# Router statistics and scores made in the stage that sums x: a four-layer graph network with expert layers

## The chip, the cores and the metric

One core of one Trainium2 chip runs the whole network in one launch. The metric is the device time of that launch in microseconds (us). Engines are named as in the profile: PE (matmul) with PEld (its weight loads), DVE (VectorE), ACT (ScalarE), POOL (GpSimd) and SP (which here only issues DMAs).

## The reference

There are 3125 nodes with 256 features and 50,000 edges. Four layers follow one another; each is a graph step and an expert step, both added to x:

```
x = x + gnn_l(layernorm(x))      # l = 0 attention, 1 sigmoid gate, 2 degree norm, 3 MLP and GCN
x = x + ffn_l(layernorm(x))      # route each node to 1 or 2 of 8 experts
```

An expert step takes the normalised rows `xn`, makes router scores `xn @ gate + bias` (8 per node), picks the best one (layer 0) or two experts, and adds the weighted outputs of their two-layer networks. In layer 2 the expert step has a layernorm of its own with gain and shift (`gamma`, `beta`), so there the rows are normalised twice before the scores.

## The kernel before

Nodes lie in T = 25 tiles of 128. The kernel is a row of stages (`Phase`), each with its own SBUF tiles, PSUM banks and semaphores; between two stages all engines meet. Per layer: project features, sum over edges, route, run the experts.

**Summing over edges.** In layers 1 to 3 `aggregate()` multiplies features with a dense 3200 x 3200 edge matrix. It goes over the destination nodes in two passes, q = 0 for tiles 0 to 12 and q = 1 for tiles 13 to 24. Each pass takes 25 source blocks (five groups g of five, k = 0 to 4; five block buffers, three slots for what DVE and ACT prepare from a block), which PE accumulates in all eight PSUM banks, 16 matmuls a block (L1071 in layer 1, L1051 in layers 2 and 3). Before PE can use a block, layer 1 needs a sigmoid (ACT, L1141) and a product (DVE, L1215), layers 2 and 3 a cast (ACT, L1150) and a three-instruction split of the features (DVE, L1223 to L1226). After a pass ACT and DVE copy the sums to SBUF (L1113, L1170), PE transposes them tile by tile (L1089), and DVE adds them to x (L1193). All adds of a pass wait for all its transposes (`tiled`, one increment for the pass), and PE's first block of q = 1 waits for all adds (`x_made`, L1036). Half of x is loaded in each pass (L1017) and stored after its adds (L993). Layer 0 has its own stage, `edge_attention()`; it ends with four pieces of tiles, each a multiply (L1626) and an add to x (L1628), and four stores (L1363).

**Routing.** `route()` is the next stage. It loads x again from HBM (L246, five DMAs), then the gate weights (L1933, L1934; in layer 2 gain and shift too), then issues the load of the experts' second weights (L2156, L2157: 8 MB and 1 MB in layers 0 and 1, half the weights in layers 2 and 3). DVE makes the row statistics (`bn_stats`, L202, one for each tile; ten small instructions on [128, 25], and a square root on ACT, L241) and normalises tile by tile (L2005). In layer 2 it does all that twice, then gain and shift in groups of five tiles (L2016, L2017). For each tile PE transposes two halves (L1958, three PSUM buffers by turns), ACT copies them to SBUF (L1984), and PE multiplies with the gate weights (L1947). When all 25 tiles are scored DVE adds the bias (L2021), and the choice of experts begins (L2025 in layer 0, L2034 else). xn is stored to HBM (L1941), from which the expert stage gathers rows by POOL (L2216).

Each engine runs its own instructions in program order, so an instruction that waits holds back all behind it on that engine.

Of the kernel before, what the change touches and what calls it, by code (L numbers as in the profile page):

```python
# [16 lines left out]
U = 5  # L17
# [14 lines left out]
B4 = 4  # L32

# [55 lines left out]
class Kernel:  # L89
    def __init__(self, nc, inp, out):  # L90
# [37 lines left out]
        self.a2 = sb("a2", [P, T])  # L128
        nb = 56
# [783 lines left out]
def aggregate(K, layer, passes, matrix, M, feat_cols, weigh=None, scale=None):  # L913
# [9 lines left out]
    attention, sigmoid = weigh == "attention", weigh == "sigmoid"  # L923
    WMAX = 13 * P
    with Phase(nc, f"agg{layer}") as ph:
# [7 lines left out]
        if weigh:  # L933
            wgt = ph.sb("wgt", [P, 3, 2 if attention else 1, WMAX])
        if attention:
            low = ph.sb("low", [P, 3, 2, WMAX])
            rows = ph.sb("rows", [P, 2, 2, 2, WMAX])
            a_low = ph.sb("a_low", [P, HEADS, T])
            den = ph.sb("den", [P, 13, 2])
            part = ph.sb("part", [P, 13, 2, HD])  # L940
        if sigmoid:
            rows = ph.sb("rows", [P, 2, 1, WMAX])
        xw = 2 * HD if attention else D
        sums = ph.sb("sums", [M, 2, WMAX])
        x = ph.sb("x", [P, 2, 13, xw])
        ps = [ph.ps(f"p{i}") for i in range(8)]
        block_in = [ph.sem(f"block_in{k}") for k in range(U)]
        rows_in = [ph.sem(f"rows_in{i}") for i in range(2)]
        x_in, stored = ph.sem("x_in"), ph.sem("stored")
        half_used = ph.sem("half_used")  # L950
        used, copied, tiled, x_made, rows_used = (ph.sem(n) for n in ("used", "copied", "tiled", "x_made", "rows_used"))
        exp_made, max_made, w_made, step = (ph.sem(n) for n in ("exp_made", "max_made", "w_made", "step"))
        NW = 2 if attention else 1
        per_bank = 3 if attention else 2
        row_dmas = 4 if attention else 1 if sigmoid else 0

        def geometry(q):

            first, count, chunks = RANGES[passes[q][0]]
# [6 lines left out]
        def x_rows(q):  # L966
            first, count, _ = geometry(q)
            v = tiles_of(K.xres[0:NP, :])[:, first:first + count, :]
            return v[:, :, passes[q][1] * xw:(passes[q][1] + 1) * xw] if attention else v

        with nc.Block() as block:

            @block.sync
            def _(e):
                def load_rows(q):

                    first, count, _ = geometry(q)
                    span = slice(first * P, (first + count) * P)
                    if q > 1:

                        e.wait_ge(rows_used, q - 1)
                    if attention:
                        hp = passes[q][1]
                        for i in range(2):
                            for v in range(2):
                                e.dma_start(rows[:, q % 2, v, i, 0:count * P], bcast(K.rows_bm[v * HEADS + 2 * hp + i, span], P)).then_inc(rows_in[q % 2], 16)
                    if sigmoid:
                        e.dma_start(rows[:, q % 2, 0, 0:count * P], bcast(K.row_a1[0, span], P)).then_inc(rows_in[q % 2], 16)

                def store_x(q):  # L990

                    e.wait_ge(x_made, q + 1)
                    e.dma_start(x_rows(q), x[:, q % 2, 0:geometry(q)[1], :]).then_inc(stored, 16)  # L993

                load_rows(0)
                for q in range(len(passes)):
# [13 lines left out]


                    if q > 1:

                        e.wait_ge(stored, 16 * (q - 1))
# [3 lines left out]
                    if q + 1 < len(passes):  # L1018
                        load_rows(q + 1)
# [3 lines left out]
                if len(passes) > 1:  # L1023
                    e.wait_ge(stored, 16 * (len(passes) - 1))
                store_x(len(passes) - 1)
                e.wait_ge(stored, 16 * len(passes))

            @block.tensor
            def _(e):
                if not weigh:  # L1030
                    exact = e.value_load(K.exact[0:1, 0:1], min_val=0, max_val=1)
                for q in range(len(passes)):
                    first, count, chunks = geometry(q)
                    if q > 0:

                        e.wait_ge(x_made, q)  # L1036
# [19 lines left out]
                    def body(g):  # L1056
                        for k in range(U):
# [3 lines left out]
                            if not weigh:  # L1061
                                e.wait_ge(counts_made, q * T + t + 1)
                                e.wait_ge(split, 3 * (q * T + t) + 3)
                            for i in range(2):
                                if weigh and i < NW:
                                    e.wait_ge(w_made, NW * (q * T + t) + i + 1)
                                c0 = 0
                                for c in range(4):
                                    n = chunks[c]
                                    rhs = wgt[:, s, i % NW, c0:c0 + n] if weigh else block_sb[:, k, c0:c0 + n]  # L1070
# [3 lines left out]
                                if attention and i == 0:  # L1074
                                    ins.then_inc(half_used, 1)
# [10 lines left out]
                    for j in range(count):  # L1086
                        b, o = j // per_bank, (j % per_bank) * 2 * M
# [4 lines left out]
            def turns_behind(e, q, block_of, evacuate):  # L1092


                def body(g):
                    for k in range(U):
                        block_of(q * T + g * U + k, g, k)
                        if q > 0 and k == 0 and isinstance(g, int) and g == 0:
                            evacuate(q - 1)
                turns(e, body)  # L1100
                if q == len(passes) - 1:
                    evacuate(q)

            @block.scalar
            def _(e):
                def evacuate(q):

                    e.wait_ge(used, T * (q + 1))
                    if q > 0:
                        e.wait_ge(tiled, q)  # L1110
# [5 lines left out]
                if attention:  # L1116
                    e.wait_ge(max_made, 1)
                for q in range(len(passes)):
                    first, count, chunks = geometry(q)
                    n = count * P  # L1120
                    if weigh:
                        e.wait_ge(rows_in[q % 2], 16 * row_dmas * (q // 2 + 1))

                        def block_of(i, g, k):
                            t, s = g * U + k, SLOT[k]
                            late = not (isinstance(i, int) and i < 3)
                            if late and not attention:

                                e.wait_ge(used, i - BACK[k] + 1)
                            if attention:  # L1130
                                hp = passes[q][1]
                                for a in range(2):
                                    if late:

                                        e.wait_ge(used if a else half_used, i - BACK[k] + 1)


                                    e.activation(wgt[:, s, a, 0:n], rows[:, q % 2, 0, a, 0:n], ACT.Exp, bias=K.a_src[:, 2 * hp + a, bass.ds(t, 1)]).then_inc(exp_made, 1)
                                    e.activation(low[:, s, a, 0:n], rows[:, q % 2, 1, a, 0:n], ACT.Exp, bias=a_low[:, 2 * hp + a, bass.ds(t, 1)]).then_inc(exp_made, 1)
                            else:  # L1140
# [1311 lines left out]
```

## Time and profile before

| | us |
|---|---|
| three runs | 4080.05, 4085.65, 4087.54 |
| median | 4085.65 |
| the profiled execution | 4084.3 |
| its span | 4082.6 |
| PE busy | 2931.4 (72%) |
| DVE busy | 2071.3 (51%) |
| ACT busy | 1090.6 (27%) |
| POOL busy | 923.5 (23%) |

The span is what lies between the first and the last instruction of the profiled execution. The busy shares are averages over stages of quite different kinds, so the rows further down are taken from single stages. In the profile PEclk is the clock that TensorE was granted, as a share of 2.4 GHz (0.50 is 1.2 GHz), and "idle before <-X" names what ended an engine's wait.

### The profile page before, as it was taken

Reading aid. Unit: us, or ns where it says so; the run is one execution under the profiler, and the core shown is the slowest. Engines: PE = TensorE matmul, PEld = TensorE weight load, DVE = VectorE, ACT = ScalarE, POOL = GpSimd, SP = SyncE. Lnnn points to the kernel's source line nnn. Section 1 sums busy time; section 2 is a strip of 40 time slices with the busy share of each in tenths; the row PEclk is TensorE's granted clock in tenths of the full one; section 3 lists DMA queues with packets and bytes.
Section 4 is the critical chain, followed back from the end, with each engine's and each line's share of the span. In section 5 each row is a group of like instructions: output and inputs, shape, how many; then the busy total and the mean of one; then the engine's idle time right before and its main releaser. Section 6 shows DMA issues by size and latency. Waiting matters only on the chain. (4 is left out here: it accounts for less than half of the span.)

```text
span 4082.6 us, 61112 instructions
## 1 busy us (share of the span) xinstructions
PE 2931.4 (72%) x15652; PEld 2347.6 (58%) x15653; DVE 2071.3 (51%) x4274; ACT 1090.6 (27%) x2524; POOL 923.5 (23%) x704
## 2 busy tenths in 40 slices
PE   3466655636777757975899599995956995895895
PEld 2133333325666646972455489994855883695784
DVE  6799989975655454448333511114355223434322
ACT  1033344422333112320222123332421222241221
POOL 0000000008767611320000033330000662000463
PEclk9798778757888767999899599997976997996998
DMA  2432333334444354642654466654862773694576
GB/s 74 164 110 97 126 132 129 129 121 110 103 95 99 83 185 157 181 120 74 226 183 135 173 201 182 182 155 145 316 230 70 186 187 96 246 317 149 146 189 192
DMA packets 371405, 632.25 MB, mean 155 GB/s; under 512 B 68308, under 2 KB 300696, under 8 KB 353656
## 3 DMA queue, kind: packets, MB, share of 16 engines
q1 hardware_dynamic: 281240, 534.14, 38.1%
q0 software_dynamic: 73216, 88.13, 11.4%
q10 hardware_dynamic: 16800, 8.20, 0.9%
q8 instruction: 68, 1.11, 0.1%
q14 instruction: 81, 0.66, 0.1%
HBM read 465.75 MB, written 167.39 MB: 155 GB/s over the span
## 5 line engine op out<-in xcount | busy, mean ns | idle before, releaser
L2294 ACT ACTIVATE blk_hidT<-blk_h,blk_w 128x128 f32<-128x128 f32 x1152 | 328.4, 368 | 866.6 <-PE blk_h L2252 866.6
L2252 PE MATMUL blk_h<-blk_xT,blk_w 128*128 128x128 f32 x4608 | 554.6, 277 | 0.0
L2252 PEld LDWEIGHTS blk_h<-blk_xT,blk_w 128*128 128x128 f32 x4608 | 536.9, 194 | 1.0
L2262 PE MATMUL blk_y<-ffn_w,blk_hidT 128*128 x2304 | 530.2, 380 | 0.0
L2216 POOL DMA_INDIRECT blk_xg<-xn,gidx x200 | 196.4, 982 | 1468.7 <-POOLq L67 1275.4
L769 PE MATMUL cnt_acc<-cnt_hot_cell,cnt_hot_src 125*128 x1216 | 293.6, 397 | 255.8 <-DVE cnt_hot_cell L876 254.7
L2262 PEld LDWEIGHTS blk_y<-ffn_w,blk_hidT 128*128 128x128 f32 x2304 | 423.2, 191 | 49.3 <-issue 0.7
L2327 DVE TENSOR_TENSOR blk_y<-blk_y,ffn_b 128x256 f32<-128x256 f32 x200 | 84.9, 424 | 720.5 <-PE blk_y L2262 714.1
L2227 POOL DMA_INDIRECT xres<-blk_y,sidx x200 | 316.9, 1585 | 580.6 <-DVE blk_y L2330 396.7
L1382 POOL DMA_INDIRECT att_got<-feat,att_index x272 | 387.3, 1424 | 159.6 <-issue 83.9
L769 PEld LDWEIGHTS cnt_acc<-cnt_hot_cell,cnt_hot_src 125*128 x1216 | 133.1, 109 | 411.0 <-issue 365.0
L853 DVE CUSTOM_DVE_ANT_0 cnt_junk<-cnt_a_row,cnt_gone 128x3200 bf16<-128x3200 f32 x100 | 347.7, 3483 | 17.5 <-ACT cnt_gone L794 10.8
L1421 PE MATMUL att_ag<-att_msg,att_hot 125*128 125x260 f32 x720 | 251.2, 509 | 102.4 <-DVE att_hot L1605 52.8
L1051 PE MATMUL agg_p<-agg_counts,agg_upper 128*128 128x416 f32 (+1 forms) x800 | 279.8, 350 | 38.2 <-ACT agg_counts L1150 27.0
L1071 PE MATMUL agg_p<-agg_wgt,agg_feat 128*128 128x384 f32 (+1 forms) x800 | 274.0, 507 | 19.5 <-DVE agg_wgt L1215 15.0
L1051 PE MATMUL agg_p<-agg_counts,agg_lower 128*128 128x416 f32 (+1 forms) x800 | 277.7, 347 | 0.0
L1421 PEld LDWEIGHTS att_ag<-att_msg,att_hot 125*128 125x128 f32 x720 | 172.6, 251 | 150.6 <-issue 85.3
L876 DVE TENSOR_SCALAR cnt_hot_cell<-cnt_cells,cnt_offset,edges_key 125x800 f16 x608 | 254.5, 480 | 0.0
L1071 PEld LDWEIGHTS agg_p<-agg_wgt,agg_feat 128*128 128x128 f32 x800 | 154.4, 193 | 138.5 <-issue 43.4
L821 ACT COPY cnt_strip<-cnt_acc 128x400 f32<-128x400 f32 x200 | 88.7, 495 | 506.5 <-PE cnt_acc L774 506.4
L1150 ACT CAST agg_counts<-agg_block 128x1664 fp32r<-128x1664 f32 (+1 forms) x100 | 151.5, 1536 | 219.0 <-PE agg_p L1051 118.0
L1215 DVE TENSOR_TENSOR agg_wgt<-agg_wgt,agg_block 128x1664 f32<-128x1664 f32 (+1 forms) x50 | 90.5, 1824 | 184.4 <-ACT agg_wgt L1141 170.8
(375 smaller groups left out, 3950.1 us busy)
## 6 DMA issues: line engine op xcount, KB each, us to landing
blk_w<-in_L_w1b SPq DMA_DIRECT2D x88, 1028.0 KB
blk_w<-in_L_w1b SPq DMA_DIRECT2D x112, 514.0 KB
agg_block<-adj SPq DMA_DIRECT2D x50, 832.0 KB, 4.4
adj<-cnt_strip SPq DMA_DIRECT2D x25, 1600.0 KB, 7.1
adjT<-cnt_counts SPq DMA_DIRECT2D x25, 1600.0 KB, 10.5
agg_block<-adj SPq DMA_DIRECT2D x50, 768.0 KB, 4.1
agg_block<-adjT SPq DMA_DIRECT2D x25, 832.0 KB, 4.3
agg_feat<-feat SPq DMA_DIRECT2D x150, 128.0 KB, 4.4
```

The costliest lines, as they stand in the source:

```text
L769: ins = e.matmul(acc[i % 2][h][:, 0:HALF], hot_src[:, at, n, :].rearrange("p a d -> p (a d)"), hot_cell[:, at, n, h * HALF:(h + 1) * HALF] ...
L853: e.tensor_tensor_reduce(junk[:, h % 2, :], a_row[:, h, :], gone[:], 1.0, -FAR, ALU.subtract, ALU.max, top_j[:, k, h:h + 1]).then_inc(top_ ...
L876: ins = e.tensor_scalar(hot_cell[:, into, n, :].rearrange("p a d -> p (a d)"), cells[:], offset[:, bass.ds(w, 1)], K.key[:, bass.ds(t + n, ...
L1051: ins = e.matmul(ps[4 * i + c][0:M, 0:n], part_[:, s, i * M:(i + 1) * M], counts[:, s, c0:c0 + n], start=isinstance(t, int) and t == 0 and ...
L1071: ins = e.matmul(ps[4 * i + c][0:M, 0:n], feat[:, k, i * M:(i + 1) * M], rhs, start=isinstance(t, int) and t == 0, stop=isinstance(t, int) ...
L1382: e.indirect_dma_start(got[:, k, i, :], None, K.feat, bass.IndirectOffsetOnAxis(ap=index[:, k, i:i + 1], axis=0)).then_inc(gathered[k], 16)
L1421: ins = e.matmul(ag[k][:, 0:FW], hot[:, k, i, :], msg[:, k, i, :], start=i == 0, stop=False)
L2216: e.indirect_dma_start(xg[:, b % B4, :], None, K.xn, bass.IndirectOffsetOnAxis(ap=K.gidx[:, b:b + 1], axis=0)).then_inc(gathered[b % B4], 16)
L2227: e.indirect_dma_start(K.xres, bass.IndirectOffsetOnAxis(ap=K.sidx[:, b:b + 1], axis=0), y[:, b % B4, :], None, bounds_check=bound, oob_is ...
L2252: ins = e.matmul(h_ps[s][c // 4][:, (c % 4) * 128:(c % 4 + 1) * 128], w1[:, s4, h * F + c * 128:h * F + (c + 1) * 128], xT[:, s, h, :], st ...
L2262: ins = e.matmul(y_ps[s][:, 0:D], hidT[:, s, c, :], w2[:, bass.ds(x_, 1), c, :].rearrange("p a f -> p (a f)"), start=c == 0, stop=c == FC - 1)
L2294: e.activation(hidT[:, s, c, :], h_ps[s][c // 4][:, (c % 4) * 128:(c % 4 + 1) * 128], func, bias=w1[:, s4, H * F + c:H * F + c + 1]).then_ ...
```

## The change

Statistics, normalising, transposes and scores leave `route()` and are done where x is still in SBUF. A tile `K.lg` that outlives the stages carries the scores; `route()` begins from it. No arithmetic is dropped.

- `aggregate()`: both halves of x are loaded in q = 0, behind the first five blocks, with the gate weights (and in layer 2 gain and shift) after them. `tiled` counts PSUM banks (two tiles), so an add waits for its own bank alone. DVE makes the first half's statistics in q = 1, after block 1; it finishes the root and normalises that half between the blocks of the last group, in layer 2 with the second round and gain and shift in the same group. The second half follows after q = 1.
- After the transposes of q = 1, PE goes over the tiles in 13 pairs. A pair's four transposes share one PSUM bank and wait for ACT's copy of the pair before; the scores of pair p-1 stand behind the transposes of pair p. The copy is one instruction for 512 columns.
- SP issues the stores of x and xn of the first half after the last block's loads, the others at the end, and waits for all four.
- `edge_attention()`: the four pieces are taken in two halves; after each half come its statistics, root and normalising (into `acc`), with the same pair loop on PE.
- Layer 2's gain and shift become two instructions a tile, with the second round's mean and root folded in.
- `route()` loads no x and no gate weights; its first DMA is the weight load. Its root, transposes, copies and xn store are gone.

```diff
 # aggregate(), SP
-                    if q > 0:
-                        store_x(q - 1)
-                    e.dma_start(x[:, q % 2, 0:count, :], x_rows(q)).then_inc(x_in, 16)
+                    if q == 0:
+                        for i in range(2):
+                            e.dma_start(rows_of(x, i), rows_of(tiles_of(K.xres[0:NP, :]), i)).then_inc(x_in[i], 16)
+                        load_rows(1)
+                        e.dma_start(gw[:], K.inp[f"L{layer}_gate"]).then_inc(w_in, 16)
...
 # aggregate(), PE
-                    ins.then_inc(tiled, 1)
+                        if j % 2 == 1 or j == count - 1:
+                            ins.then_inc(tiled, 1)
+                def score(p):
+                    e.wait_ge(xT_made, p + 1)
+                    for n, t in enumerate(PAIRS[p]):
+                        for h in range(H):
+                            ins = e.matmul(lg_ps[0:P, t * E:(t + 1) * E], xT[:, p % 2, (n * H + h) * P:(n * H + h + 1) * P], gw[:, h, :], start=h == 0, stop=h == H - 1)
+                    ins.then_inc(scored, 1)
+                for p, of in enumerate(PAIRS):
+                    e.wait_ge(xn_made, of[-1] + 1)
+                    if p >= 1:
+                        e.wait_ge(xT_made, p)
+                    for n, t in enumerate(of):
+                        for h in range(H):
+                            ins = e.transpose(xT_ps[:, (n * H + h) * P:(n * H + h + 1) * P], xn[:, t, h * 128:(h + 1) * 128], K.ident[0:P, 0:P])
+                    ins.then_inc(turned, 1)
+                    if p >= 1:
+                        score(p - 1)
+                score(len(PAIRS) - 1)
 # aggregate(), DVE; between(g, k) runs after block (g, k) of q = 1
+                    if (g, k) == (0, 0):
+                        evacuate(0)
+                    if (g, k) == (0, 1):
+                        stats(0, x)
+                    if (g, k) == (G - 1, 0):
...
+                        finish_root(0, 0)
+                        normalise(FIRST_T[:7])
+                    if (g, k) == (G - 1, 1):
+                        normalise(FIRST_T[7:])
+                        if pre:
+                            stats(0, xn)
+                    if pre and (g, k) == (G - 1, 3):
+                        finish_root(0, 1)
+                        gains(FIRST_T[:6])
+                    if pre and (g, k) == (G - 1, 4):
+                        gains(FIRST_T[6:])
...
+                evacuate(1)
+                stats(1, x)
+                finish_root(1, 0)
+                normalise(REST_T)
+                if pre:
+                    stats(1, xn)
+                    finish_root(1, 1)
+                    gains(REST_T)
+                e.wait_ge(scored, len(PAIRS))
+                link(e.tensor_tensor(K.lg[:], lg_ps[0:P, 0:T * E]...
 # route()
-                load_x(e, K, x, x_in)
...
                 w_load(e)
-                e.wait_ge(xn_made, T)
-                e.dma_start(tiles_of(K.xn), x[:]).then_inc(stored, 16)
-                e.wait_ge(stored, 16)
```

## Rows read from the trace of the kernel before

**Rows 1.** Waits of DVE, whole span: engine, line, releaser: total us, times, longest.
```profile
DVE route_lg L2021 <- PE route_lg_ps L1947: 84.7, 4, 22.5
DVE route_st L202 <- DMA route_x<-xres: 42.3, 7, 10.8
```

**Rows 2.** Timeline, end of layer 0's attention to its experts: start, us, engine, line.
```profile
1475.66 2.02 DVE L1626 TENSOR_TENSOR att_acc<-att_acc,att_rden 128x1792 f32<-128x1792 f32 x1
...
1499.29 8.75 DVE L202 BATCH_NORM_STATS2 route_st<-route_x 128x6 f32<-128x256 f32 x25 [9.17 <-DMA route_x<-xres]
...
1508.08 0.20 DVE L205 TENSOR_TENSOR route_mean<-route_st 128x25 f32<-128x25 f32 x1
...
1510.69 2.67 DVE L2005 TENSOR_SCALAR route_x<-route_x,route_mean,route_rstd 128x256 f32<-128x256 f32 x8
...
1541.75 0.36 DVE L2025 TENSOR_REDUCE route_best<-route_lg 128x25 f32<-128x200 f32 x1
...
1571.06 0.82 DVE L2302 MEMSET blk_fill<- 128x256 f32 x3 [1.15 <-PEq L67]
```

**Rows 3.** Timeline of the route loop in layer 1: one tile's copy and the next.
```profile
2279.41 0.37 ACT L1984 COPY route_xT<-route_xTp 128x256 f32<-128x256 f32 x1 [0.80 <-PE route_xTp L1958]
...
2280.58 0.37 ACT L1984 COPY route_xT<-route_xTp 128x256 f32<-128x256 f32 x1 [0.80 <-PE route_xTp L1958]
```

**Rows 4.** Windows: stretch, length, busy by engine, then PEclk, DMA share, GB/s.
```profile
1500.00:1535.00 35.00, 23.72 (x120) 23.35 (x120) 18.05 (x62) 7.67 (x21) 0.00 (x0) 0.50 1.02 401
1535.00:1541.00 6.00, 6.00 (x33) 6.00 (x31) 0.00 (x0) 2.71 (x6) 0.00 (x0) 0.50 0.41 146
...
2850.00:2860.00 10.00, 10.00 (x55) 9.92 (x54) 1.84 (x6) 3.37 (x4) 0.00 (x0) 1.00 1.05 403
...
2926.90:2931.40 4.50, 4.45 (x24) 4.05 (x24) 0.00 (x0) 0.53 (x1) 0.00 (x0) 0.62 0.04 17
...
2936.90:2941.50 4.60, 4.58 (x14) 4.60 (x15) 1.41 (x5) 0.00 (x0) 0.00 (x0) 0.50 0.91 315
2941.50:3008.60 67.10, 67.10 (x387) 66.84 (x386) 20.01 (x66) 32.07 (x22) 0.00 (x0) 1.00 0.86 302
...
3609.20:3612.30 3.10, 3.06 (x26) 2.81 (x26) 0.01 (x1) 2.33 (x2) 0.00 (x0) 1.00 0.55 210
```

**Rows 5.** Timeline of layer 1: between the passes, the end of q = 1, routing's choice.
```profile
2101.55 4.73 PE L1089 MATMUL agg_p<-ident,agg_sums 128*128 128x128 f32 x26 [2.18 <-DVE agg_sums L1170]
2106.31 4.40 DVE L1193 SCALAR_TENSOR_TENSOR agg_x<-agg_p,agg_x 128x256 f32<-128x256 f32 x13 [4.82 <-PE agg_p L1089]
...
2110.76 9.42 PE L1071 MATMUL agg_p<-agg_wgt,agg_feat 128*128 128x384 f32 x21 [4.49 <-DVE agg_x L1193]
...
2242.45 1.95 DVE L1170 COPY agg_sums<-agg_p 128x384 f32<-128x384 f32 x4 [12.04 <-PE agg_p L1071]
...
2306.03 0.36 DVE L2034 TENSOR_REDUCE route_top<-route_lg 128x25 f32<-128x200 f32 x1
```

**Rows 6.** Timeline of layer 2: block 5 of q = 0, between the passes, end of q = 1, choice.
```profile
2860.05 0.30 DVE L1223 TENSOR_SCALAR agg_top<-agg_feat 128x256 int32<-128x256 int32 x1 [5.35 <-DMA agg_feat<-feat]
...
2931.44 5.18 DVE L1193 SCALAR_TENSOR_TENSOR agg_x<-agg_p,norm,agg_x 128x256 f32<-128x256 f32 x13 [6.39 <-PE agg_p L1089]
...
2936.91 0.66 PE L1051 MATMUL agg_p<-agg_counts,agg_upper 128*128 128x384 f32 x1 [5.51 <-DVE agg_top L1223]
...
3008.70 1.95 DVE L1170 COPY agg_sums<-agg_p 128x384 f32<-128x384 f32 x4 [6.93 <-PE agg_p L1051]
...
3101.80 0.36 DVE L2034 TENSOR_REDUCE route_top<-route_lg 128x25 f32<-128x200 f32 x1
```

**Rows 7.** Timeline of layer 3: q = 1's start and end, routing's choice.
```profile
3617.76 0.66 PE L1051 MATMUL agg_p<-agg_counts,agg_upper 128*128 128x384 f32 x1 [5.51 <-DVE agg_top L1223]
...
3691.24 4.17 PE L1089 MATMUL agg_p<-ident,agg_sums 128*128 128x128 f32 x24 [2.04 <-DVE agg_sums L1170]
...
3753.83 0.36 DVE L2034 TENSOR_REDUCE route_top<-route_lg 128x25 f32<-128x200 f32 x1
```

More of the change, by code:

```diff
@@ L922, in aggregate @@
     F32R = mybir.dt.float32r
-    attention, sigmoid = weigh == "attention", weigh == "sigmoid"
+    E = EXPERTS
+    sigmoid = weigh == "sigmoid"
+    pre = layer == 2
     WMAX = 13 * P
@@ L957, in geometry @@
+        nw = 2 + (2 if pre else 0)
+        rounds = 2 if pre else 1
+        WIDE = [RANGES[passes[q][0]] for q in range(2)]
+        PAIRS = []
+        for first, count, _ in WIDE:
+            PAIRS += [list(range(t, min(t + 2, first + count))) for t in range(first, first + count, 2)]
+        FIRST = (WIDE[0][1] + 1) // 2
         def geometry(q):
-            first, count, chunks = RANGES[passes[q][0]]
+            first, count, chunks = WIDE[q]
             if weigh:
@@ L964, in geometry, with rows_of @@
             return first, count, [2 * (pairs // 4 + (c < pairs % 4)) for c in range(4)]
[L966 removed]
+        def rows_of(v, q):
             first, count, _ = geometry(q)
[L968 to L969 removed]
+            return v[:, first:first + count, :]
         with nc.Block() as block:
@@ L1022, in _ @@
                     body(G - 1)
[L1023 to L1026, printed above, removed]
+                    if q == 1:
+                        store_x(0)
+                        store_xn(0)
+                store_x(1)
+                store_xn(1)
+                e.wait_ge(stored, 16 * 4)
             @block.tensor
@@ L1031, in _ @@
                     exact = e.value_load(K.exact[0:1, 0:1], min_val=0, max_val=1)
-                for q in range(len(passes)):
+                for q in range(2):
                     first, count, chunks = geometry(q)
                     if q > 0:
-                        e.wait_ge(x_made, q)
+                        e.wait_ge(x_made, first)
                     def split_body(g):
@@ L1114, in evacuate, with root, pair @@
                         c0 += w
-                if attention:
-                    e.wait_ge(max_made, 1)
-                for q in range(len(passes)):
+                def root(q, i):
+                    first, count, _ = geometry(q)
+                    e.wait_ge(asked, rounds * q + i + 1)
+                    e.activation(sq[:, first:first + count], rstd[:, first:first + count], ACT.Sqrt).then_inc(given, 1)
+                def pair(p):
+                    e.wait_ge(turned, p + 1)
+                    if p >= 2:
+                        e.wait_ge(scored, p - 1)
+                    n = len(PAIRS[p]) * H * P
+                    e.copy(xT[:, p % 2, 0:n], xT_ps[:, 0:n]).then_inc(xT_made, 1)
@@ L1119, in _ @@
+                for q in range(2):
                     first, count, chunks = geometry(q)
-                    n = count * P
+                    n = sum(chunks)
                     if weigh:
[L1122 to L1140, printed above, removed]
-                                e.activation(wgt[:, s, 0, 0:n], rows[:, q % 2, 0, 0:n], ACT.Sigmoid, bias=K.a2[:, bass.ds(t, 1)]).then_inc(exp_made, 1)
-                    else:
-                        n = sum(chunks)
-                        def block_of(i, g, k):
@@ new lines, in body @@
+                            if q == 1 and isinstance(g, int):
+                                if (g, k) == (0, 0):
+                                    evacuate(0)
+                                if (g, k) == (G - 1, 0):
+                                    root(0, 0)
+                                if pre and (g, k) == (G - 1, 2):
+                                    root(0, 1)
+                    turns(e, body)
+                evacuate(1)
+                for p in range(3):
+                    pair(p)
@@ L1157, in _ @@
+                root(1, 0)
+                for p in range(3, FIRST):
+                    pair(p)
+                if pre:
+                    root(1, 1)
+                for p in range(FIRST, len(PAIRS)):
+                    pair(p)
             @block.vector
@@ new lines, in evacuate @@
+                    e.wait_ge(x_in[q], 16)
+                    for j in range(count):
+                        if j % 2 == 0:
+                            e.wait_ge(tiled, (j // 2) + 1 + (0 if q == 0 else (WIDE[0][1] + 1) // 2))
+                        v = ps[j // 2][0:P, (j % 2) * D:(j % 2 + 1) * D]
+                        e.scalar_tensor_tensor(out=x[:, first + j, :], in0=v, scalar=1.0 if scale is None else scale[:, first + j:first + j + 1], in1=x[:, first + j, :],
+                                               op0=ALU.mult, op1=ALU.add).then_inc(x_made, 1)
@@ L1230 @@
+                link.settle()
 CH = 4
```

405 lines of the change are left out of this document (224 added, 181 removed).

## The prediction

> **What bounds the kernel now.** I read the list of waits first, then the timeline from the end of each summing stage to the choice of experts, then windows of clock and DMA share. The waits show DVE idle for 84.7 us in front of four instructions, the bias add of each layer, and for 42.3 us on loads of x that the stage before had just stored [rows 1]. The timelines show why: from the last piece of layer 0's attention to the choice of experts the engines work one after another, DVE on statistics (8.75 us for 25 tiles), then PE on transposes and scores [rows 2]. The route loop advances one tile in 1.17 us [rows 3], with PE busy for all of 6.00 us at a granted clock of 0.50 [rows 4]. It is bound by PE, at 25 x 1.17 = 29.3 us a layer. Between the passes PE stands still while 13 adds run, 4.49 us in layer 1 and 5.51 us in layers 2 and 3 [rows 5 to 7], and the next pass begins at clock 0.50 [rows 4]. All these stretches lie on the path, since nothing of the next stage runs beside them.
>
> **The change part by part.** Prices from rows: bn_stats 8.75/25 = 0.35 us a tile; small instructions and root 1510.69 - 1508.08 = 2.6, of which about 1.1 lie before the root; normalising 0.33 a tile (2.67 for eight) [rows 2]; an add 4.40/13 = 0.34, with layer 2's scale 5.18/13 = 0.40 [rows 5, 6]; a stage change 1.15 [rows 2].
>
> *Layer 0.* The first half's multiply and add, four instructions, start at 1475.66 and take 2 x 2.02 + 2 x 1.75 (six sevenths of it), to 1483.2. Statistics of 13 tiles (4.6), root (2.6) and normalising (4.2) end at 1494.7. The other two pieces (7.0), 12 statistics (4.2), and root (2.6) end at 1508.5. PE does 13 tiles from 1491 to about 1507, hidden under this, then waits; from 1509.2 it does the scores of the last pair (0.7), 12 tiles x 1.17 = 14.1, and the last score (0.95): 1524.9. The bias add (0.4) and a stage change bring the choice to 1526.4, against 1541.75 [rows 2]. **-15.4 us.** What is late next is still PE's loop, only half of it. The square root's table load goes to ACT while that waits for DVE, and costs nothing. SP's six stores end before 1526.
>
> *Layer 1.* Between the passes 26 transposes (4.73) and 13 adds (4.40) now run beside each other, an add one bank behind: 0.8 + 4.40 + 0.1 = 5.3 instead of 2110.76 - 2101.55 = 9.2 [rows 5]: -3.8. PE then idles about half a microsecond and keeps its clock, where it lost half of 4.6 us [rows 4]: -2.2 (0 to -2.3). The first half's statistics and normalising stand between blocks of 131.7/25 = 5.3 us [rows 5], which PE sets, and DVE has slots for two blocks' lead: 5.7 us of statistics and 7.4 of root and normalising in two blocks hide in it. ACT changes its table twice there, under the same cover; without it two changes of some 1 to 2 us each. After q = 1, T0 = 2242.45: copies 2.0, transposes 4.73 x 24/26 = 4.4, then 25 tiles x 1.17 = 29.3, last score 0.95, bias 0.4, stage change with the first memset 1.35: choice at T0 + 38.4. Beside PE's first 13 tiles (to T0 + 21.6) DVE does adds, statistics, root and normalising of the rest (from T0 + 2.8: 4.1 + 4.2 + 2.6 + 3.9, to T0 + 17.6), which is in time. Before it was 2306.03 - 2242.45 = 63.6 [rows 5]: -25.2. Gone are the store of x, a stage change, the load, and the whole of DVE's part. **-31.2 us.**
>
> *Layer 2.* (a) At the start, the second half of x (1.54 MB) and four small loads (gain and shift 0.26 MB) are queued on SP ahead of block 5. DMA is full there, share 1.05 at 403 GB/s [rows 4], so block 5 lands (1.54 + 0.26)/0.403 = 4.5 us later. PE's slack for it is about 1: its split starts at 2860.05, the cast takes 1.6, and PE's 80 matmuls before it end near 2862 (14 by 2850, 55 per 10 us). +3.5 (bounds 0, if the queue lets blocks pass, and +9, twice that). (b) Between the passes: from 2926.95 to 2936.91 = 10.0 before [rows 4, 6]; now 0.8 + 5.18 = 6.0: -4.0; clock -2.1; but 13 statistics and seven small ones (4.6 + 1.1) in front of the split of block 2 end about 1.9 later than PE wants it at full clock: -4.2 in all. (c) In the last group DVE gets 21.2 us more: root and 7 normalisings 3.5; 6 and second statistics 7.7; root and 6 tiles of gain and shift (12 x 0.34) 5.2; 7 tiles 4.8, partly after the pass; a block lasts 67.1/24.2 = 2.77 and a split 20.01/22 = 0.91 [rows 4]. With three slots a split can lead PE by two blocks: the splits of blocks 21 to 24 end 5.4, 14.0, 15.0 and 21.1 us after block 18, PE wants them at 5.5, 8.3, 11.1 and 13.8. The stalls sum to 21.1 - 13.8 = 7.3, and at most 2.2 more if the clock falls in the stall: +9 (bounds +5, +15). (d) After q = 1, T0 = 3008.70 on the old schedule: the copies end 2.0 late at 4.0, since DVE is still at the last 7 tiles; adds 0.4 + 4.8 (9.2), statistics 4.2, root 3.1, normalising 3.9, statistics 4.2, root 2.6, first pair's gain and shift 1.4: T0 + 28.6. PE has by then done the first half. Then 0.7 + 14.1 + 0.95 + 0.4 + 1.35 = 17.5: T0 + 46.1 against 93.1 [rows 6]: -47.0. **-38.7 us.**
>
> *Layer 3.* Start +3.5 as in layer 2 (1.54 MB alone, but less slack). Between the passes 3.06 + 5.51 = 8.6 becomes 0.5 + 5.2 = 5.7, the clock's 1.4 and the stalled statistics cancel: -2.5. Last group, 13 normalisings and a root: +1. Tail: T0 = 3689.23, two before the transposes' start [rows 7]: 2.0 + 4.2 + 29.3 + 0.95 + 0.4 + 1.35 = 38.2 against 64.6: -26.4. **-24.4 us.**
>
> Two things carry all of this and the trace of before does not have them. The pair loop's cost: its work is the same as that of 25 tiles, but one PSUM bank serves all pairs, so a pair's transposes wait for ACT's copy of 512 columns (0.37 is for 256 [rows 3], so at most 0.74, and some 0.25 for the two hand-overs). PE has the scores of the pair before as cover, more than half of 2.34 us. I take it as hidden; with no cover a pair costs 1.0 more. Its clock: 0.50, as the route loop had; at 1.00 PE halves and the chain of transposes, copy and hand-overs would set about 1.7 us a pair.
>
> The sum is -15.4 - 31.2 - 38.7 - 24.4 = -109.7 us, on the profiled execution's 4084.3 (span 4082.6 and 1.7 around it), which is 1.4 under the median of three runs: **3975 us**, about -2.7%. A difference under 0.2% (8 us) would not be told from none.
>
> On the clock between the passes the rows disagree: layer 3's 26 transposes ran at 1.00, layer 2's 24 at 0.62 [rows 4]. The Trainium skill, "TensorE: Matmul & The Clock Gate", Part 4: PE-mode transpose, says that transposes do not bring the full clock, as they do not count as work in the same way. Layer 3's row speaks against that for a stretch that follows matmuls; the route loop's 0.50 agrees. By the rule q = 1 would start at the low clock again, and the sum would be some 2.5 us less.
>
> **The rivals.**
> *The weight load becomes the end of the stage.* In layers 0 and 1 some 9.4 MB are loaded from routing's start. Before, they ran beside the loop, 1500 to 1535 at 401 GB/s [rows 4]. Now the whole rest of routing is 1571.06 - 1541.75 = 29.3 us, and 9.4/0.401 = 23.4. It hides with 6 us to spare in layer 0. At 300 GB/s it would take 31 us, and each of the two layers would give back 2, with the first experts' weights queued behind it for perhaps 5 more: 3989. For it: the load's head start is gone. Against: the row's rate, with stores beside it.
> *The pair chain is not covered.* 13 x 1.0 us in layers 1 and 3 and 6 x 1.0 in 0 and 2: +38, 4013. For it: one bank where there were three. Against: the loop's PE time.
> *The pair loop runs at the full clock* since it now comes straight after matmuls: 0.64 us a pair, 12.5 pairs in layers 1 and 3 and 6 in 0 and 2: -24, 3951. Against: transposes lower the clock in layer 2's row.
> *Slower than before.* With DVE's work between the blocks, PE works in bursts, and q = 1 stays at clock 0.50. Place: the 25 blocks of each second pass. Price: they last about 131.6 us in layer 1 and 71.7 in layers 2 and 3 (2110.76 to 2242.4; 2936.91 to 3008.6 [rows 5, 6]), and at half clock twice that, +275: 4250. It decides against the change once more than 40% of these passes (110/275) runs at 0.50. Against it: after an idle of 5.51 us the clock was back after 4.6 us of the same matmuls, and stayed at 1.00 for 67 us [rows 4]; the new stalls are in two groups of five.
> *The change gives nothing*, because x or xn comes from HBM late. Nothing waits for the new stores but the stage's end, 10 us after them in my schedule.
>
> **How the numbers follow.** The forecast, with its own range 3955 to 3995 from the bounds of (a), (c) and the clock: 0.57. Full clock 0.13, uncovered chain 0.13, weights 0.09, slower 0.04, nothing 0.02, and 0.02 for gains under the forecast by other ways. The range 3940 to 4015 takes in the first four cases. Faster 0.94, within 0.2% 0.02, slower 0.04.
>
> **What would show it.** Right: the wait of the bias add falls from 84.7 us to under 45 in sum; the loads of x in routing are gone; the route stage is about 29 us in layer 0; PE's pairs follow each other every 2.3 to 2.4 us at PEclk 0.50; between the passes PE waits less than 2.5 us; in layer 2 PE stands still some 7 us in the last group, and block 5 of q = 0 is waited for 3 to 4 us. Wrong: a pair over 3 us; the expert stage waiting for its second weights; PEclk 0.50 over more than a few microseconds of q = 1. The prediction fails outright if layers 1 to 3 together give under 60 us.

## The result, and the profile after

The changed kernel takes 3984.17 us (median of four runs, 3982.68 to 3986.18) against 4086.6 beside it: a ratio of 0.9758, with a 95% interval of 0.9747 to 0.9769. The forecast was 3975, in a range of 3940 to 4015. The profiled execution has a span of 3980.9 us, 101.7 less than before; 109.7 were forecast.

DVE's waits, as in [rows 1]: the bias add now stands once in attention and three times in the summing stages.

```profile
DVE lg L1313 <- PE agg_p L1100: 46.0, 3, 18.8
...
DVE lg L1799 <- PE att_lk L1577: 12.9, 1, 12.9
```

84.7 us have become 58.9, and the 42.3 us for loads of x in routing are gone. The forecast's "under 45 in sum" was too low, and its own schedule says so: by that, DVE is done at T0 + 17.6 in layer 1 and PE's last score at T0 + 36.7, a wait of 19 us, with as much in layer 3 and 16 in layer 0 (1508.5 to 1524.9), over 50 us before layer 2 is counted. The stages shrank as forecast all the same: DVE's work has moved out of their ends, and what is left there is more waiting.

The timeline of layer 0 [rows 2] after the change:

```profile
1484.36 4.34 DVE L1769 BATCH_NORM_STATS2 att_st<-att_x 128x6 f32<-128x256 f32 x13
...
1502.36 4.02 DVE L1769 BATCH_NORM_STATS2 att_st<-att_x 128x6 f32<-128x256 f32 x12
...
1509.57 1.11 PE L1587 MATMUL att_lk<-ident,att_acc 128*128 128x128 f32 x4 [1.28 <-DVE att_acc L1796]
...
1525.68 0.37 DVE L1799 TENSOR_TENSOR lg<-att_lk,att_gb 128x200 f32<-128x200 f32 x1 [12.93 <-PE att_lk L1577]
...
1527.84 0.36 DVE L2132 TENSOR_REDUCE route_best<-lg 128x25 f32<-128x200 f32 x1
```

The first half's pairs run under DVE's second half, and PE then waits 1.28 us for that. The next table has the stages, by the start of the rows that bound them (layer 0: from the reciprocal ahead of the pieces to the choice; elsewhere first block, copies of the sums after either pass, choice). What lies between the end of the second pass and the choice is called a layer's tail below. The four rows that bound layer 2's stages after the change:

```profile
2796.18 0.29 DVE L1296 TENSOR_SCALAR agg_top<-agg_feat 128x256 int32<-128x256 int32 x1 [9.56 <-DMA agg_feat<-feat]
...
2884.80 2.08 DVE L1189 COPY agg_sums<-agg_p 128x416 f32<-128x416 f32 x4 [2.01 <-PE agg_p L1056]
...
2977.09 1.94 DVE L1189 COPY agg_sums<-agg_p 128x384 f32<-128x384 f32 x4
...
3021.26 0.36 DVE L2141 TENSOR_REDUCE route_top<-lg 128x25 f32<-128x200 f32 x1
```

| stage, us | before | after | change | forecast |
|---|---|---|---|---|
| layer 0, end of attention to choice | 66.91 | 51.87 | -15.0 | -15.4 |
| layer 1, end of first pass to end of second | 143.04 | 138.35 | -4.7 | -6.0 |
| layer 1, end of second pass to choice | 63.58 | 37.78 | -25.8 | -25.2 |
| layer 2, first pass | 79.06 | 88.62 | +9.6 | +3.5 |
| layer 2, end of first pass to end of second | 85.73 | 92.29 | +6.6 | +6.8 |
| layer 2, end of second pass to choice | 93.10 | 44.17 | -48.9 | -49.0 |
| layer 3, first pass | 79.63 | 86.68 | +7.1 | +3.5 |
| layer 3, end of first pass to end of second | 82.17 | 80.49 | -1.7 | -1.5 |
| layer 3, end of second pass to choice | 64.60 | 38.03 | -26.6 | -26.4 |

(Layer 2's 2.0 us of late copies, which the forecast had in the tail, stand in the second pass here.) These sum to -99.4; the rest of the 101.7 lies between these stages (layer 1's first pass is there), in differences of one or two microseconds whose causes are open. The shortfall is almost all in two rows, the first passes of layers 2 and 3: +16.7 instead of +7.0.

What the first pass of layer 2 looks like: SP's issues, ACT's first instruction for block 5, then windows of clock and DMA share.

```profile
2795.96 8.10 SPq L1016 DMA_DIRECT2D agg_x<-xres  x2
...
2804.10 6.17 SPq L1018 DMA_DIRECT2D agg_gw<-in_L_gate  x1
...
2812.10 0.34 SPq L1011 DMA_DIRECT2D agg_block<-adj  x1
```

```profile
2819.59 1.58 ACT L1157 CAST agg_counts<-agg_block 128x1664 fp32r<-128x1664 f32 x1 [11.60 <-DMA agg_feat<-feat]
```

```profile
2811.00:2816.00 5.00, 4.48 (x24) 4.09 (x22) 0.00 (x0) 0.00 (x0) 0.00 (x0) 1.00 1.11 355
2816.00:2822.00 6.00, 0.69 (x2) 0.68 (x3) 0.92 (x3) 1.58 (x1) 0.00 (x0) 0.82 1.02 404
2822.00:2830.00 8.00, 8.00 (x33) 7.75 (x32) 2.77 (x9) 4.75 (x3) 0.00 (x0) 0.71 0.89 325
```

SP is held for 14 us in its issues, while DMA runs at full share throughout; block 5's load goes out at 2812 and can be used at 2819.59, 21.7 us after PE's first matmul (2797.86); before it was 14.5 (2845.58 to 2860.05 [rows 6]). PE stands still 5.8 us (the middle window holds most of it, with 0.69 of 6.00 us busy), and then runs at a lowered clock (0.71 over 8 us).

The tail of layer 3 holds a second surprise. ACT and PE of its pair loop, and then windows of it:

```profile
3619.47 0.58 ACT L1138 COPY agg_xT<-agg_p 128x512 f32<-128x512 f32 x1 [3.69 <-PE agg_p L1110]
...
3620.86 0.58 ACT L1138 COPY agg_xT<-agg_p 128x512 f32<-128x512 f32 x1 [0.81 <-PE agg_p L1110]
...
3626.71 0.21 ACT L1131 ACTIVATE agg_sq<-agg_rstd 128x12 f32<-128x12 f32 x1 [3.86 <-DVEq L1218]
...
3627.54 1.09 PE L1110 MATMUL agg_p<-ident,agg_xn 128*128 128x128 f32 x4 [3.13 <-ACT agg_xT L1138]
...
3637.45 0.58 ACT L1138 COPY agg_xT<-agg_p 128x512 f32<-128x512 f32 x1 [1.27 <-PE agg_p L1110]
...
3639.90 0.58 ACT L1138 COPY agg_xT<-agg_p 128x512 f32<-128x512 f32 x1 [1.87 <-PE agg_p L1110]
```

```profile
3619.00:3622.00 3.00, 2.23 (x20) 1.99 (x19) 3.00 (x9) 1.17 (x2) 0.00 (x0) 1.00 0.00 0
...
3628.00:3650.00 22.00, 21.89 (x108) 21.82 (x107) 3.98 (x13) 5.05 (x9) 0.00 (x0) 0.50 0.21 73
```

The first pairs follow each other in 1.39 us at clock 1.00. Then ACT waits 3.86 us for DVE at the second half's square root, which stands behind the third copy in its program, and PE waits 3.13 us with it. After that a pair takes 2.45 us at clock 0.50.

### The profile page after: what moved, and what is told of

Read it like the earlier page. It is cut to its first block and busy times, and to the rows that moved or that the text cites. A ratio compares the mean times of both kernels' runs of the same rounds, so it can differ in the third digit from the quotient of the medians.

```text
span 3980.9 us, 61040 instructions
## 1 busy us (share of the span) xinstructions
PE 2940.1 (74%) x15652; PEld 2353.9 (59%) x15653; DVE 2075.6 (52%) x4349; ACT 1085.5 (27%) x2483; POOL 925.1 (23%) x704
## 5 line engine op out<-in xcount | busy, mean ns | idle before, releaser
L771 PE MATMUL cnt_acc<-cnt_hot_cell,cnt_hot_src 125*128 x1216 | 302.1, 407 | 249.5 <-DVE cnt_hot_cell L878 248.3
L1056 PEld LDWEIGHTS agg_p<-agg_counts,agg_upper 128*128 128x128 f32 x800 | 156.3, 195 | 52.1 <-issue 39.8
```

What stands on the lines that cost most here:

```text
L771: ins = e.matmul(acc[i % 2][h][:, 0:HALF], hot_src[:, at, n, :].rearrange("p a d -> p (a d)"), hot_cell[:, at, n, h * HALF:(h + 1) * HALF] ...
L1056: ins = e.matmul(ps[4 * i + c][0:M, 0:n], part_[:, s, i * M:(i + 1) * M], counts[:, s, c0:c0 + n], start=isinstance(t, int) and t == 0 and ...
```

## The experiments

All are compared with the changed kernel by the stages of the table above, and by ratio to the kernel before on the same chip.

**Up-front loads.** x1_late:

```diff
+                    e.dma_start(rows_of(x, q), rows_of(tiles_of(K.xres[0:NP, :]), q)).then_inc(x_in[q], 16)
                     if q == 0:
-                        for i in range(2):
-                            e.dma_start(rows_of(x, i), rows_of(tiles_of(K.xres[0:NP, :]), i)).then_inc(x_in[i], 16)
                         load_rows(1)
+                    else:
                         e.dma_start(gw[:], K.inp[f"L{layer}_gate"]).then_inc(w_in, 16)
...
```

> The load of x's second half and of the gate weights, gain and shift goes back to the second pass, behind its first five blocks; the first half stays in the first pass. Theory A (the up-front loads cost what the trace of the changed kernel shows: PE idle 5.8 us before block 5 in layer 2 and 4.2 in layer 3, and after that a restart at clock 0.50 that costs about 2.3 each): first passes shorten by 7 to 10 us in layer 2 and 6 to 7 in layer 3, 14 to 16 us in all against the changed kernel, ratio to the kernel before about 0.972. Theory B (only the bytes of 1.8 MB count and the clock does not): 3.5 us in each, 7 in all, ratio about 0.974. If the loads only move their cost into the second pass: no gain.

Measured: 3967.34 us, ratio 0.9725 (0.971 to 0.9739). The first passes take 80.91 us in layer 2 (-7.7) and 80.20 in layer 3 (-6.5), 14.2 together; the second passes do not get longer (90.64 and 80.47). PE's wait at block 5 of layer 2 and the eight microseconds after it:

```profile
2811.32 0.45 PE L1056 MATMUL agg_p<-agg_counts,agg_upper 128*128 128x416 f32 x1 [0.25 <-ACT agg_counts L1157]
```

```profile
2811.20:2819.20 8.00, 7.88 (x41) 7.79 (x42) 2.76 (x9) 4.76 (x3) 0.00 (x0) 1.00 1.02 403
```

The wait of 5.8 us is 0.25, the clock stays at 1.00, and 41 matmuls fit where there were 33. Theory A.

gates_late leaves both halves of x in the first pass, with `if q == 0:` around them, and moves only the small loads.

> Only the four small loads (gate weights, bias, gain, shift: 0.27 MB, in layer 3 12 KB) go to the second pass; both halves of x stay in the first. In the trace of the changed kernel SP's issue of the gate weights takes 6.2 us in layer 2 and 5.1 in layer 3. Theory A (SP is held there by a queue that is full of x's rows, so the next issue would be held instead): block 5 comes 0 to 1 us earlier, total gain 0 to 2 us. Theory B (the small load itself, 32 bytes a row, holds SP and the queue): block 5 comes 5 to 6 us earlier in both layers, the waits of PE go, 10 to 14 us gained.

Measured: 3978.18 us, ratio 0.9739 (0.9724 to 0.9755), whose interval overlaps that of the changed kernel. The stages are sharper: 86.83 us in layer 2 (-1.8) and 86.48 in layer 3 (-0.2). SP's issues in layer 2:

```profile
2798.97 8.19 SPq L1016 DMA_DIRECT2D agg_x<-xres  x2
2807.53 5.03 SPq L1011 DMA_DIRECT2D agg_block<-adj  x1
```

With the gate weights gone, block 5's own issue is held for 5.03 us. The hold goes with x's rows ahead in the queue and not with the small load behind them: theory A.

**DVE work between the blocks.** spread unrolls DVE's and ACT's second pass and hands out the same instructions in small pieces:

```diff
-                    if (g, k) == (0, 1):
-                        stats(0, x)
...
+                    b = g * U + k
+                    if 1 <= b <= 4:
+                        rows_stats(FIRST_T[cut[b - 1]:cut[b]], x)
+                    if b == 7:
+                        finish_root(0, 0)
...
+                    if pre and 18 <= b <= 23:
+                        gains(FIRST_T[2 * (b - 18) + 1:2 * (b - 18) + 3])
```

> The first half's statistics, normalising, second statistics and gain and shift are cut into pieces of at most four tiles and put between the blocks 1 to 23 of the second pass, where they stood in two groups of five. Theory A (DVE work that is longer than a block's slack stalls PE, and the same work in small pieces hides): in layer 2 the second pass falls from 82.2 us to 71 to 74 and PE's waits for the feature split (6.2 us) vanish; layer 3 falls by 1 to 2 us, layer 1 not at all; 9 to 13 us in all. Theory B (the stalls come from the transfers of that stretch, DMA share 0.99): no change beyond 2 us.

Measured: 3971.86 us, ratio 0.9731 (0.9718 to 0.9744). From the end of the first pass to that of the second: layer 2 80.57 us (-11.7), layer 3 78.22 (-2.3), layer 1 137.20 (-1.1); the last is no effect of the edit, since x1_late, gates_late and two_banks show 137.4 to 137.6 without it. PE's waits for the lower half of the split, which had been this in the changed kernel

```profile
PE agg_p L1056 <- DVE agg_lower L1299: 8.0, 4, 5.4
```

are gone. Theory A for layer 2, whose tail is 1.1 us longer with it (45.26); layer 3's 2.3 us are of the size of the scatter that the later kernels show there (78.1 to 80.1 with the same pieces).

**The pair loop's PSUM bank.** two_banks:

```diff
-                    if p >= 1:
-                        e.wait_ge(xT_made, p)
+                    if p == 1:
+                        e.wait_ge(x_made, WIDE[1][0] + 2)
+                    if p >= 2:
+                        e.wait_ge(xT_made, p - 1)
...
-   ins = e.transpose(xT_ps[:, ...
+   ins = e.transpose((xT_ps, ps[0])[p % 2][:, ...
```

> Odd pairs are transposed into a second PSUM bank (one that held sums and is free by then), so a pair's transposes wait for the copy of the pair before the last, not of the last. Theory A (the pair loop is bound by PE at 1.2 GHz; the one bank is covered by the scores): a pair falls from 2.455 us at most to 2.35, 1.4 us in layers 1 and 3 and 0.7 in layers 0 and 2, 0 to 4 us in all. Theory B (the hand-overs of the one bank cost a microsecond a pair): 13 us in layers 1 and 3 and 6 in layers 0 and 2, about 38 in all. Granted clock in the loop stays 0.50 by A.

Measured: 3976.93 us, ratio 0.9745 (0.973 to 0.976), within the intervals no different. Tails: layer 1 36.24 (-1.5), layer 3 36.97 (-1.1), layer 2 44.43 (+0.3), layer 0 51.62 (-0.25). The 38 us of theory B did not come, so the one bank is covered. Theory A's pair of 2.35 us did not come either: at the half clock a pair still takes 2.45 us with two banks, copy to copy in layer 3.

```profile
3635.14 0.59 ACT L1140 COPY agg_xT<-agg_p 128x512 f32<-128x512 f32 x1 [1.87 <-PE agg_p L1112]
3637.60 0.59 ACT L1140 COPY agg_xT<-agg_p 128x512 f32<-128x512 f32 x1 [1.87 <-PE agg_p L1112]
```

**Two undone parts.** adds_wait lets the first add of a pass wait for all its transposes again (`if j == 0: e.wait_ge(tiled, 7)`, and 13 in the second pass).

> One part undone: the adds to x wait again for all transposes of their pass, everything else as in the changed kernel. Theory A (adds beside transposes are worth what the prediction said): from the end of the first pass to the end of the second +3.9 us in layer 1, +4.0 in layer 2, +2.9 in layer 3; after the second pass +4 in layer 2, where DVE is on the path, and 0 in layers 1 and 3, where PE's pair loop is: 12 to 16 us in all. Theory B (the second pass waits for its transfers, DMA share 0.99 in layer 2, so an earlier start is lost again): 4 us in layer 1 alone.

Measured: 4003.07 us, ratio 0.9804 (0.9788 to 0.9821). To the end of the second pass: +3.5, +3.1 and +4.2 us in layers 1, 2 and 3, close to A. Behind it +3.1, +4.6 and +3.6, where A had 0, 4 and 0: the later adds make the second half's root late, and ACT, and PE behind it, wait there; in layer 3 the transposes of the sums also ran at a lower clock (4.28 us, not 2.84). How much of the 3.6 each has is left open. In all that is 22 us by the stages, where A had 12 to 16.

first_late moves all DVE work on the first half behind the second pass (`between` keeps only the copies of the sums and the adds).

> In layers 1 to 3 the first half's statistics, normalising, gain and shift come after the second pass, ahead of the second half's; no more DVE work stands between blocks. Theory A (after the second pass PE's pair loop is the path, and needs its first tiles at once): the pair loop begins some 11 us later, choice +10.7 in layer 1, +10 in layer 3 less 1 to 2 for the freed last group; in layer 2 the second pass falls by 11 to 12 and the tail rises by 29: +17. In all +34 to +40 against the changed kernel, ratio about 0.984. Theory B (DVE's work is hidden by PE either way): under +10.

Measured: 4018.54 us, ratio 0.9837 (0.9821 to 0.9854). Tails: layer 1 48.43 (+10.7), layer 3 49.38 (+11.4), layer 2 72.33 (+28.2); second passes of layers 2 and 3 78.41 (-13.9) and 78.12 (-2.4). Sum +34: theory A.

**The root in ACT's program.** root_late:

```diff
-                for p in range(3):
+                lead = 3 if pre else 5
+                for p in range(lead):
                     pair(p)
                 root(1, 0)
```

> In layers 1 and 3 ACT takes the second half's square root after five pairs' copies, not after three; nothing else differs from the changed kernel, whose ACT stands still at that root in layer 3 (PE idle 3.13 us before the fourth pair, granted clock 1.00 before it and 0.50 after). Theory A (the idle, not the loop, drops the clock): pairs go on at 1.40 us until the first half is done; layer 3's tail falls by 3.1 plus about 1 us for each pair kept at 1.00, 6 us or more; layer 1, which has hardly an idle there, stays within 1 us. Theory B (the loop itself loses the clock a few microseconds after the dense matmuls end, as in layer 1, where it fell at the third pair without an idle): only the 3.1 us of waiting less the slower pairs come back, layer 3's tail falls by 2 to 3 us, layer 1's by 0 to 1.

Measured: 3974.46 us, ratio 0.9733 (0.972 to 0.9746). Layer 3's tail 34.67 us (-3.4), layer 1's 35.49 (-2.3). Windows of layer 3's pair loop:

```profile
3618.40:3621.40 3.00, 2.23 (x21) 1.99 (x20) 3.00 (x9) 1.17 (x2) 0.00 (x0) 1.00 0.00 0
3621.40:3624.40 3.00, 3.00 (x27) 2.93 (x25) 3.00 (x10) 1.17 (x2) 0.00 (x0) 0.90 0.83 291
3624.40:3627.40 3.00, 3.00 (x17) 3.00 (x16) 2.39 (x15) 1.23 (x3) 0.00 (x0) 0.50 0.73 241
```

PE is busy for all of 3.00 us on both sides of the fall to 0.50: the loop loses the clock without an idle. Theory B for layer 3, at a little more than its 2 to 3 us. In layer 1 the fall came two pairs later than in the changed kernel, which neither theory had. ACT's table load for the root is no explanation: in the changed kernel the clock falls just ahead of it, with PE busy.

```profile
2232.60:2232.80 0.20, 0.20 (x3) 0.20 (x4) 0.20 (x1) 0.20 (x1) 0.00 (x0) 0.78 1.06 358
2232.80:2233.00 0.20, 0.20 (x3) 0.20 (x3) 0.20 (x2) 0.18 (x2) 0.00 (x0) 0.50 1.01 343
```

```profile
2232.99 1.28 ACT L1131 ACT_TABLE_LOAD   x1
```

Why layer 1's fall moved is left open.

**The parts together.** mix is x1_late and spread, mix2 adds two_banks, mix3 root_late as well.

> x_late's placement of the loads and spread's small pieces together. If the two gains stand on different stretches they add: first passes 7.7 us shorter in layer 2 and 6.5 in layer 3, second passes 11.7, 2.3 and 1.1 shorter in layers 2, 3 and 1: 26 to 30 us under the changed kernel, ratio about 0.9685. If the loads, now in the second pass, meet the DVE pieces (late gain and shift, DMA share 0.99): half of spread's gain is lost, ratio 0.971.

> The same with two PSUM banks in the pair loop. Expected 2 to 4 us under mix (1.5 in layer 1, 1.1 in layer 3, 0.2 in layer 0, nothing in layer 2, where DVE sets the pairs). If the bank does not matter: the same as mix.

> Late loads, small pieces, two banks and the later root together. By theory A of each part: some 3 us (up to 6) under the version without the later root, 3955 or a ratio of 0.968 to 0.969; by theory B of the root 2 to 3 us. If the two banks already cover the wait at the root, no gain over it.

Measured: mix 3960.78 us, 0.9702 (0.9686 to 0.9718); mix2 3959.41, 0.9692 (0.9676 to 0.9708); mix3 3948.58, 0.9672 (0.9659 to 0.9685). In mix the first passes are short (80.81 and 80.70), layer 2's second takes 81.44, but layer 3's 80.11, so that the sum is 24 us by the spans (3956.6 against 3980.9), under the 26 to 30 expected. mix2 against mix: tails -2.3 in layer 1, -1.1 in layer 3, as expected of the bank; by ratio the two are not told apart. mix3 against mix2: -4.5 in layer 3 (32.58) and -1.8 in layer 1 (33.61), together the 6 us that its theory A had as the most; by ratio the intervals of these two overlap as well. mix3 beats the changed kernel by 33 us by the spans (3947.7) and 35 by the ratios.

**Dense matmuls in the pair loop.** warm2 and warm5 add matmuls of 512 columns, whose sums nobody reads, to mix3's pair loop in layers 2 and 3, two or five a pair:

```diff
+                    if not weigh and p >= 2:
+                        for _ in range(2):
+                            e.matmul(ps[2][0:M, 0:512], upper[:, 0, 0:M], counts[:, 0, 0:512], start=True, stop=True)
```

> Built on mix3. In layers 2 and 3, PE runs two more matmuls of 512 columns after each pair's scores from the third pair on, whose sums nobody reads: extra work. Theory A (the granted clock in the pair loop falls because transposes and scores of 8 columns are thin work, and dense matmuls hold it, as in the passes over the blocks): the loop stays at 1.00 for longer, a pair takes some 1.8 us instead of 2.45, layer 3's tail falls by up to 5 us under mix3 although PE has more to do; layer 2's, where DVE sets the second half, by 0 to 4. Theory B (the clock falls for another reason, or two matmuls are too few): at 0.50 the extra work is two times some 0.43 us a pair, layer 3's tail grows by 8 to 10 us.

> The same with five extra matmuls a pair. Theory A: clock 1.00 throughout, but 1.1 us more work a pair at that clock: pairs of 2.4 us, layer 3's tail within 2 us of mix3's. Theory B: 0.50 stays, 2.1 us more a pair, layer 3's tail 20 to 24 us longer.

Measured: warm2 3950.73 us, 0.9694 (0.9674 to 0.9714); warm5 3957.82, 0.97 (0.9684 to 0.9716). Layer 3's loop in mix3, then in warm2:

```profile
3598.00:3602.00 4.00, 4.00 (x21) 3.96 (x22) 3.83 (x15) 1.23 (x3) 0.00 (x0) 0.50 0.04 11
3602.00:3606.00 4.00, 4.00 (x22) 4.00 (x20) 0.89 (x3) 1.17 (x2) 0.00 (x0) 0.50 0.54 188
```

```profile
3601.00:3605.00 4.00, 4.00 (x31) 3.67 (x31) 3.83 (x15) 1.53 (x3) 0.00 (x0) 1.00 0.03 10
3605.00:3609.00 4.00, 4.00 (x33) 3.63 (x31) 0.93 (x3) 1.17 (x2) 0.00 (x0) 1.00 0.52 184
```

With two extra matmuls a pair the clock stays at 1.00 to the end, and layer 3's tail falls to 28.80 us (-3.8) with more work done: theory A there. In layer 2 PE waits for DVE between the halves and comes back at 0.50. Two matmuls do not raise it again, five do; windows of warm2 and of warm5 after that wait:

```profile
2982.50:2986.50 4.00, 4.00 (x16) 3.48 (x16) 2.10 (x6) 0.59 (x1) 0.00 (x0) 0.50 0.23 83
```

```profile
2982.90:2986.90 4.00, 4.00 (x29) 3.53 (x27) 2.04 (x6) 0.59 (x1) 0.00 (x0) 1.00 0.24 88
```

At 0.50 the extra work is paid in full: layer 2's tail is 50.74 us in warm2, 46.55 in warm5, 44.98 in mix3. In layer 3 warm5 began its loop at a lower clock than warm2 and took 39.62 us, more than A's bound:

```profile
3590.00:3594.00 4.00, 3.76 (x24) 3.52 (x23) 4.00 (x12) 1.07 (x2) 0.00 (x0) 0.72 0.00 2
```

This window ends before the first extra matmul (3595.30), so the low start is not the work of the extra ones; what set it is open. Once at 1.00, a pair with five of them takes 2.5 us (its transposes start at 3600.63, the next at 3603.14), no less than a pair without them at 0.50. So two a pair were a gain in layer 3 and a loss in layer 2, and over the whole launch neither version is shown to be faster than mix3. Two a pair in layer 3 alone were not tried.

## Why the prediction was right, and where its sizes were off

The path was right: of nine stages seven came out within 1.4 us, and first_late (+34) and spread (-11.7 in layer 2, where the forecast had 9 of stalls and 2 of late copies) show that the early half and the stalls of layer 2's last group have about the sizes given.

The mis-sized term is step (a) of layer 2, "block 5 lands (1.54 + 0.26)/0.403 = 4.5 us later", and its twin in layer 3: +3.5 each, measured +9.6 and +7.1, in layer 2 above the upper bound of +9. Two things were missing. Block 5 became usable 7.2 us later relative to PE's first matmul, not 4.5. Part of that is the rate: with x's 1 KB rows in the queue DMA moved some 350 GB/s at full share (355 from 2811 to 2816), not the 403 of the row read; at 350 the same 1.8 MB take 5.1 us. The other 2 us are not traced. And the stall was priced at its length alone, though the forecast knew that PE comes back at 0.50 after an idle of 5.51 us [rows 4]. The window after the stall has 33 matmuls in 8.0 us, which take 33 x 10/55 = 6.0 at full clock [rows 4]: 2.0 us more. The stall and its clock, 5.8 + 2.0 = 7.8, are close to what x1_late gave back in layer 2 (7.7). In both layers it gave back 14.2 of the 16.7; where the other 2.5 come from is open.

The clock between the passes: "PE keeps its clock, -2.2" failed in layer 1. The changed kernel's rows and windows there show 0.98 over the end of the transposes and the wait, and 0.68 just after the second pass began:

```profile
2086.39 3.06 PE L1092 MATMUL agg_p<-ident,agg_sums 128*128 128x128 f32 x26 [2.18 <-DVE agg_sums L1189]
2091.61 18.73 PE L1076 MATMUL agg_p<-agg_wgt,agg_feat 128*128 128x384 f32 x52 [2.16 <-DVE agg_x L1196]
```

```profile
2088.00:2093.00 5.00, 2.84 (x18) 2.15 (x17) 5.00 (x12) 0.92 (x1) 0.00 (x0) 0.98 0.06 20
2093.00:2098.00 5.00, 5.00 (x12) 2.71 (x11) 4.93 (x19) 0.00 (x0) 0.00 (x0) 0.68 0.00 0
```

From the transposes to the next pass's first block PE now takes 5.2 us (2086.39 to 2091.61), as forecast (5.3), but its wait in that was 2.2 us, not half a microsecond. What was gained is 4.7 us in place of 6.0: 4.0 by the adds beside the transposes, and some 0.7 where the clock was to give 2.2. In layer 2 the second pass began at 0.50, after a wait of 1.17 us; in layer 3 it began at 1.00, after 1.61 us:

```profile
2894.00:2896.00 2.00, 1.13 (x4) 1.16 (x5) 1.97 (x7) 0.00 (x0) 0.00 (x0) 0.50 0.00 0
...
3538.00:3540.00 2.00, 2.00 (x11) 2.00 (x10) 2.00 (x6) 0.13 (x1) 0.00 (x0) 0.50 0.03 13
...
3542.00:3544.00 2.00, 1.86 (x11) 1.89 (x12) 2.00 (x7) 0.00 (x0) 0.00 (x0) 1.00 0.00 0
```

So the length of the wait does not tell which level comes; what does is open. The Trainium skill, "TensorE: Matmul & The Clock Gate", Part 4: PE-mode transpose, says that transposes do not bring the full clock. Layer 2's 0.50 agrees with that and layer 3's 1.00 does not: the transposes there were at 0.50 from 3538 to 3540, and without any other work of PE the clock was 1.00 when the second pass began.

The pair loop came out at the forecast total by luck, by errors that cancel: in layers 1 and 3 the first three pairs ran at 1.00 (1.39 us), which only a rival had; in layer 3 PE then lost 3.13 us behind ACT's root, which was not in the sum; and the rest ran at 0.50, but at 2.45 us a pair against 2.34.

The rivals. The weight load was hidden: after routing's start at 1527.6 the window 1540 to 1550 moves 420 GB/s, that of 1550 to 1557.7 only 87, and the expert stage of layer 0 took 246.6 us before and after. The uncovered chain is refuted by two_banks, which gave some 3 us and not 38. The full clock held for three pairs of thirteen. Of the slower outcome, q = 1 at the low clock, there is no trace: layer 2's blocks from 2902 to 2950 ran at 1.00 for all of 48 us.

## What to carry to other kernels

Cut work that is moved under other work to the slack of one unit of it: in layer 2's second pass the same DVE work cost 11.7 us more in two lumps than in pieces. Queue late a load that is wanted late, even when its bytes seem to fit: here it made the block behind it late, and the stall of PE was paid twice, in its 5.8 us and in 2.0 us of lowered clock after it. In each engine's program look at what a waiting instruction has behind it: in layer 3 one square root that stood two pairs too early cost 3 us.

## What the runs showed of the hardware that was not expected

In layer 3 of root_late the granted clock fell from 1.00 to 0.50 in a loop of transposes and matmuls of 8 columns with PE busy for the whole of the windows around the fall. In warm2, with two extra matmuls of 512 columns a pair, the same loop stayed at 1.00 (layer 3); after a wait at 0.50 two did not bring it back and five did (layer 2 of warm2 and warm5). In layer 3 of the changed kernel the clock rose from 0.50 to 1.00 between the passes while PE had done nothing but transposes since the last block.

A DMA issue on SP is not a fixed cost: the same small load of the gate weights took 1.74 us to issue in layer 0 and 2.22 in layer 2 in the kernel before, and 6.17 behind x's rows in layer 2 of the changed one; where it was taken away (gates_late) the next issue took 5.03.
